# One program block for three stages, earlier padding rows, and W2's two parts side by side

### What does this kernel compute?

```python
x = x + attention(layernorm(x), Qw, Kw, Vw)
t = layernorm(x) @ W_in + b_in
probs = softmax(t @ W_gate + b_gate); topv, topi = top_k(probs, 2); topv /= sum(topv)
mid = relu(einsum('nd,edh->neh', t, W1) + b1)
eout = einsum('neh,ehd->ned', mid, W2) + b2
moe_out = einsum('ne,ned->nd', route, eout)
out = x + moe_out @ W_out + b_out
```

### Which lines change?

All stages stand in one program block, and waits on semaphores stand where a block's end stood before. The padding rows are written when unit 14 has been counted, 512 rows for each expert where 384 were written after unit 15; unit 15's scatter waits for them, where unit 16's did. W2's high and low part lie side by side in one tensor, so the high part of `mid` meets both in one matmul of 512 columns; the two halves of the sum are added by VectorE.

```diff
@@ one block @@
+        block = keep.enter_context(nc.Block())
...
-            block = ctx.enter_context(nc.Block())
@@ stage 1, padding rows @@
-                    elif it == ("place", NH - 1, 0):
+                    elif it == ("place", NH - 2, 0):
...
-                            sp.dma_start(xs[bass.ds(r, TS + P), :].rearrange("(p a) d -> p a d", p=P),
-                                         pad[:].unsqueeze(1).to_broadcast([P, TS // P + 1, ROW])).then_inc(padded, 16)
+                            sp.dma_start(xs[bass.ds(r, 2 * TS), :].rearrange("(p a) d -> p a d", p=P),
+                                         pad[:].unsqueeze(1).to_broadcast([P, 2 * TS // P, ROW])).then_inc(padded, 16)
...
-                        if u == NH:
+                        if u == NH - 1:
                             pool.wait_ge(padded, 16 * (E + 1))
...
-                        if it[1] == NH - 1:
+                        if it[1] == NH - 2:
                             dve.tensor_copy(pad_row[:], cnt[0:1, :]).then_inc(counted, 1)
@@ stage 2 @@
-            w2 = [[sb(f"w2{p}{k}", [P, HC, D], F32R) for k in "hl"] for p in range(2)]
+            w2 = [sb(f"w2{p}", [P, HC, 2, D], F32R) for p in range(2)]
...
-                sp.dma_start(xr[0][:], xs[0:TS, :].rearrange("(a q) d -> q a d", q=P)).then_inc(in_x[0], 16)
+                sp.wait_ge(pv_done, chunk0[NT])
                 sp.dma_start(b1s[0][:], b1d[0]).then_inc(in_b[0], 16)
                 sp.dma_start(b2s[0][:], rows_bcast(b2[0], P)).then_inc(in_b[0], 16)
+                sp.wait_ge(tables, 1)
+                sp.wait_ge(scattered, 16 * K2 * NT)
+                sp.dma_start(xr[0][:], xs[0:TS, :].rearrange("(a q) d -> q a d", q=P)).then_inc(in_x[0], 16)
...
-                for p in range(2):
-                    pool.wait_ge(e_stored[p], 32 * ((NTILES - p + 1) // 2))
...
+                act.wait_ge(pv_done, chunk0[NT])
...
-                                last = mm3(pe, ps_e[p][s][:, 0:D], [m[:, h, s * P:(s + 1) * P] for m in midT],
-                                           [w[:, h, :] for w in w2[p]], h == 0, h == HC - 1)
+                                mh, ml = (m[:, h, s * P:(s + 1) * P] for m in midT)
+                                pe.matmul(ps_e[p][s][:], mh, w2[p][:, h].rearrange("q k d -> q (k d)"),
+                                          start=(h == 0), stop=False)
+                                last = pe.matmul(ps_e[p][s][:, 0:D], ml, w2[p][:, h, 0, :], start=False,
+                                                 stop=(h == HC - 1))
...
-                keep_warm(pe, ps_e[0][0], 12)
+                keep_warm(pe, ps_o[0], 12)
...
                     for s in range(2):
                         r = dve.tensor_tensor(esb[p][:, s, :], ps_e[p][s][:, 0:D], b2s[p][:], ALU.add)
+                    r.then_inc(e_half, 1)
+                    dve.wait_ge(e_half, t + 1)
+                    for s in range(2):
+                        r = dve.tensor_tensor(esb[p][:, s, :], ps_e[p][s][:, D:2 * D], esb[p][:, s, :], ALU.add)
                     r.then_inc(e_out, 1)
@@ stage 3 @@
+                for p in range(2):
+                    sp.wait_ge(e_stored[p], 32 * ((NTILES - p + 1) // 2))
                 for h in range(NB):
                     load(h)
```

More of the change, by code:

```diff
@@ L414, in _ @@
                             r = sp.snap(sp.value_load(pad_row[0:1, e:e + 1], min_val=0,
-                                                      max_val=E * REGION - TS - P))
-                            sp.dma_start(xs[bass.ds(r, TS + P), :].rearrange("(p a) d -> p a d", p=P),
-                                         pad[:].unsqueeze(1).to_broadcast([P, TS // P + 1, ROW])).then_inc(padded, 16)
+                                                      max_val=E * REGION - 2 * TS))
+                            sp.dma_start(xs[bass.ds(r, 2 * TS), :].rearrange("(p a) d -> p a d", p=P),
+                                         pad[:].unsqueeze(1).to_broadcast([P, 2 * TS // P, ROW])).then_inc(padded, 16)
                         sp.dma_start(xs[E * REGION:E * REGION + TS, :].rearrange("(p a) d -> p a d", p=P),
@@ L987, in build_kernel @@
             e_full = sem("e_full")
+            e_half = sem("e_half")
             e_out = sem("e_out")
@@ L1077, in split_w2 @@
                         act.wait_ge(in_w2[p], 16 * (half(t) + 1))
-                    nc.scalar.copy(w2[p][0][:, 2 * q:2 * q + 2, :], w2r[p][:, 2 * q:2 * q + 2, :]).then_inc(w2_hi, 1)
+                    nc.scalar.copy(w2[p][:, 2 * q:2 * q + 2, 0, :], w2r[p][:, 2 * q:2 * q + 2, :]).then_inc(w2_hi, 1)
                 def rows_hi(t):
@@ L1180, in split_w2 @@
                     at = slice(2 * q, 2 * q + 2)
-                    dve.tensor_tensor(w2[p][1][:, at, :], w2r[p][:, at, :], f32(w2[p][0][:, at, :]),
+                    dve.tensor_tensor(w2[p][:, at, 1, :], w2r[p][:, at, :], f32(w2[p][:, at, 0, :]),
                                       ALU.subtract).then_inc(w2_lo, 1)
```

### What did one profiled run look like?

One profiled execution on the slowest core, in us unless ns is written; L12 is line 12 of the kernel. 1 busy time (PEld: TensorE's weight loads), 2 busy tenths in 40 slices (PEclk: granted clock), 3 DMA queues, 4 the chain that ended last, 5 costly groups with the idle time before them and its releaser, 6 DMA issues. The chain is left out here.

```text
span 1110.4 us, 22270 instructions
## 1 busy us (share of the span) xinstructions
PE 1055.9 (95%) x7543; PEld 984.9 (89%) x7543; DVE 872.3 (79%) x2261; ACT 549.9 (50%) x1218; POOL 211.2 (19%) x265
## 2 busy tenths in 40 slices
PE   7999999999999999999649999999999999999868
PEld 7888888888888888887549999999999999999858
DVE  6988888877777777676538888888888888888568
ACT  3444444434434444444216656666665665665334
POOL 1001111111111111101201222212222212212270
PEclk9999999999999999999869999999999999999979
DMA  3212111110111101001667676676676676676566
GB/s 94 76 49 67 58 59 58 45 53 24 53 48 39 39 29 44 29 21 39 153 138 248 220 243 223 217 247 223 216 248 225 215 245 226 208 245 233 171 227 228
DMA packets 117344, 153.33 MB, mean 138 GB/s; under 512 B 14941, under 2 KB 99103, under 8 KB 117281
## 3 DMA queue, kind: packets, MB, share of 16 engines
q1 hardware_dynamic: 110464, 135.71, 38.1%
q0 software_dynamic: 6816, 16.83, 4.2%
HBM read 123.85 MB, written 30.49 MB: 139 GB/s over the span
## 5 line engine op out<-in xcount | busy, mean ns | idle before, releaser
L1092 ACT ACTIVATE mid<-ps_h,b1s 128x256 f32<-128x256 f32 x312 | 132.2, 481 | 167.9 <-PE ps_h L41 163.4
L1058 POOL DMA_INDIRECT expert_rows<-esb,eidx x78 | 77.6, 995 | 364.5 <-DVE esb L1207 343.4
L533 ACT ACTIVATE scores<-scores,negm 128x512 f32<-128x512 f32 (+2 forms) x144 | 98.8, 687 | 80.6 <-DVE negm L816 80.6
L1193 DVE CAST midTh<-mid 128x512 fp32r<-128x512 f32 x156 | 72.2, 463 | 54.7 <-ACT mid L1092 54.7
L810 DVE CUSTOM_DVE_ANT_0 scores<-ps_s,causal 128x512 f32<-128x512 f32 (+2 forms) x144 | 92.8, 645 | 27.2 <-PE ps_s L41 17.4
L1195 DVE TENSOR_TENSOR midTl<-mid,midTh 128x512 fp32r<-128x512 f32 x156 | 109.6, 702 | 5.3
L486 POOL DMA_INDIRECT routed_rows<-trow,slot x64 | 62.8, 981 | 237.6 <-DVE slot L896 211.0
L696 PE MATMUL ps_o<-V,PT0h 128*128 128x512 f32 x272 | 102.7, 410 | 2.2 <-DVE PT0l L823 2.2
L696 PE MATMUL ps_o<-V,PT1h 128*128 128x512 f32 x256 | 97.3, 412 | 0.3 <-DVE PT1l L823 0.2
L39 PE MATMUL ps_e<-w20h,midTh 128*128 128x256 f32 x320 | 92.0, 288 | 0.0
L39 PE MATMUL ps_h<-xrTh,w10h 128*128 128x256 f32 x320 | 90.6, 283 | 1.4 <-DVE xrTl L1186 1.4
(11 more groups left out here) (237 smaller groups left out, 3330.7 us busy)
## 6 DMA issues: line engine op xcount, KB each, us to landing
scores<-in_L_ffn_W_dram SPq DMA_DIRECT2D x40, 1024.0 KB, 7.3
w1r<-in_L_ffn_W_dram SPq DMA_DIRECT2D x19, 1024.0 KB, 5.0
w2r<-in_L_ffn_W_dram SPq DMA_DIRECT2D x19, 1024.0 KB, 7.4
xr<-routed_rows SPq DMA_DIRECT2D x39, 257.0 KB, 2.8
yt<-expert_rows SPq DMA_DIRECT2D x16, 512.0 KB, 5.3
b2s<-in_L_ffn_b_dram SPq DMA_DIRECT2D x39, 128.0 KB, 3.1
xn<-in_L_attn_x_dram SPq DMA_DIRECT2D x16, 256.0 KB, 2.9
xres<-in_L_attn_x_dram SPq DMA_DIRECT2D x32, 128.0 KB, 2.6
```

What stands on the lines that cost most here:

```text
L533: nc.scalar.activation(p, p, ACT.Exp, bias=negm[:, i:i + 1], scale=SCALE, accum_out=lsum[:, i, c:c + 1]).then_inc(exp_done, 1)
L1058: pool.indirect_dma_start(yk, bass.IndirectOffsetOnAxis(ap=eidx[p][:, s:s + 1], axis=0), esb[p][:, s, :], None, bounds_check=K2 * S - 1, o ...
L1092: r = nc.scalar.activation(mid[:, h, :], ps_h[q % 2][:, k * TS:(k + 1) * TS], ACT.Relu, bias=b1s[p][:, h:h + 1])
L1193: dve.tensor_copy(midT[0][:, at, :], mid[:, at, :]).then_inc(mid_hi, 1)
```

### How long did it take before?

| what | before |
|---|---|
| median of 3 runs | 1112.51 us (1110.07 to 1112.74) |
| the profiled execution, its time and its span | 1112.23 us, 1110.4 us |
| TensorE busy, share of the span | 1055.9 us, 95% |
| VectorE busy | 872.3 us, 79% |
| ScalarE busy | 549.9 us, 50% |
| GpSimd busy | 211.2 us, 19% |
| TensorE busy in 565 to 575 us | 0.00 of 10 us |
| TensorE busy in 1040 to 1060 us | 11.90 of 20 us, granted clock 0.86 |
| TensorE busy in 1060 to 1065 us | 4.73 of 5 us, granted clock 0.55 |

### What was predicted before the run?

TensorE was taken to bound the kernel in the expert stage. From 1112.5 us, 4 (wider matmul), 10 (passage in) and 4 (passage out) came off, giving 1094.5; predicted 1094 us, range 1084 to 1105.

### What happened to the run time?

The kernel now needs 0.92% less time.

| what | after | ratio to before, 95% interval |
|---|---|---|
| median of 4 runs | 1101.20 us (1100.85 to 1101.42), before 1111.91 | 0.9908 [0.9892, 0.9924] |
| span of the profiled execution | 1099.2 us, before 1110.4 | |
| VectorE busy, share of the span | 900.2 us, 82% | |

The account below looks back on a forecast made before the run.

Parts of the forecast that it names:

- three terms: Wider W2 matmul in the expert stage, 4 us; passage into that stage, 10 us; passage out of it, 4 us.
- the third: Passage from the expert stage into the last stage: a gain estimated at 4 us.
- W2's high and low part side by side: Expert stage: three 256-column matmuls become one of 512 and one of 256, same columns, one instruction fewer; about 4 us gained.
- The reason: Expert stage: columns stay, one instruction goes; a pair's next starts 0.35 us later, where three matmuls take 0.357 us.
- The price: Expert stage: second pair of additions on VectorE, about 0.8 us a tile; VectorE about 11.2 us, under TensorE's 11.8.
- the feared way to a slower kernel: Expert stage: VectorE limits at 12.4 us a tile, costing 19.5 us against 14 gained; end 1118 us; chance of slower 0.07.
- The passage into the expert stage: First expert-row fetch waits only for tables and scatter: at best 14.0 us back, 10 counted.
- a lower clock: Start of the expert stage: TensorE may start at a lower clock, one reason for counting 10 us of 14.0.
- The passage out of it into the last stage: Loads no longer wait for a block end, GpSimd's additions start sooner, less 0.8 us for last additions: 4 us gained.
- GpSimd's additions start sooner: Start of the last stage: counted as a gain within the 4 us estimated for the passage out.

### Why was the prediction right and wrong?

The direction was right and 1101.2 us lay within 1084 to 1105, but only 10.7 us came where 18 were forecast. The kernel is faster because the expert stage starts 9.5 us earlier and runs 3.8 us shorter; the 6.0 us by which the last stage's loads came sooner were lost again, as that stage grew by 8.1 us while GpSimd's additions held VectorE up. Two of the forecast's three terms held; the third had the wrong sign, and that the time still fell into the range is the range's width and not a merit of the sum.

- W2's high and low part side by side, one matmul of 512 columns for two of 256, forecast 4 us: with the parts put back in two tensors alone, the kernel took 3.7 us longer, and from the first expert matmul to the one behind the last its trace shows 465.46 us against 461.60. The reason held as well: one instruction fewer in three, columns as before, pairs every 0.35 us where three matmuls took 0.357. The price held: two pairs of additions took 0.76 us each a tile, VectorE rose from 87 to 92% of the stage and still waited 0.70 us in a tile. So the feared way to a slower kernel, VectorE as the limit, didn't occur: TensorE stayed busy for 100 of 100 us.
- The passage into the expert stage, forecast 10 us of at most 14.0: the first expert matmul came 9.5 us earlier. The wait between the tile tables and the fetch of the first expert rows fell from 13.99 to 0.03 us, and 5.9 us were lost ahead of it, because the earlier padding ran beside unit 14's scatter and VectorE stood 8.15 us waiting for that scatter. With the padding alone put back to its old place that wait was 2.16 us, the kernel took 1103.8 us, and the first expert matmul still came 6.2 us earlier than before. So the move was worth about 2.6 us, and most of this term comes from the rest of the change there: no wait for a block's end, and loads and weight splits that start ahead of the fetch. One part of the forecast went the other way: it took something off in case TensorE started at a lower clock, but the granted clock was 1.00 at the start of the stage (570 to 575 us), where it had been 0.52 (575 to 580 us), and from fetch to first matmul it took 1.4 us less. So the closeness of 9.5 to 10 is in part luck.
- The passage out of it into the last stage, forecast 4 us: **this is the step that failed**, in the words "GpSimd's additions start sooner", counted as a gain. The loads of expert rows did start 6.0 us sooner after the last expert matmul. But GpSimd's additions of the bias b_out to the residual rows, which had waited for the block's end, now began at 1039.8 us and ran beside VectorE's first weighing (a token's expert rows scaled by their routing weights and added), and that instruction took 13.9 us where the median is 0.48; TensorE had no weighed rows to work on until 1060 us. The last stage grew from 50.2 to 58.3 us. The term was 2.1 us of loss (8.1 less 6.0), not 4 of gain.

The main cause of the missing gain is this meeting of two engines, and it is shown: with GpSimd's additions taken out, the kernel before took 1104.93 us and the kernel after 1087.85, so the change is worth 17.1 us where nothing collides, close to the 18 forecast. The additions cost the last stage 6.2 us before and 13.8 us after. With all additions kept, but each made to wait until VectorE has weighed the next pair, the kernel took 1089.6 us, 0.982 of the kernel before. A low granted clock is not the cause: without the additions it was only 0.64 to 0.68 over the first 10 us of the last stage too, and that stage took 44.6 us.

The hint stood in the trace of before: there 16 additions spanned 22.1 us beside VectorE's weighings, of which the longest took 1.55 us where the median was 0.47. That shows the collision and not its later size. The additions followed each other without a gap there too, so the lack of a gap alone doesn't explain why one weighing was held for 13.9 us after the change; that stays open.

The page "SBUF — State Buffer" of the Trainium skill says under "Who interferes with whom" that a VectorE instruction with two SBUF inputs contends with a GpSimd instruction that reads SBUF, and under "Summary: rules for kernel authors" that the second to issue blocks until the first finishes. The traces agree on who meets: the weighing, with its two large inputs in SBUF, was held up, while in the kernel before VectorE's subtractions and additions with one input in PSUM took 0.68 us beside GpSimd's additions and without them. On how long, the measurement differs: after the change the weighing was held past eleven further additions that began after it had, not to the end of one.

### What carries over to other kernels?

When a barrier goes, ask of each engine what it will now run beside, above all an engine off the critical path: a barrier can keep apart two engines that hold each other up. Look at the most that an instruction took, not only at its mean: 0.47 us in the median and 1.55 at most before was the sign of a collision that took 13.9 us after. And a transfer moved earlier to get it off one path may sit on another: the padding left the last scatter's way and came into unit 14's.

### What did the runs show of the hardware that was not expected?

A VectorE instruction of 0.48 us stood for 13.9 us until GpSimd had finished a run of additions of 1.25 us each; in the kernel with the padding back in its old place it was 13.8 us, and in the one with W2's parts in two tensors 13.1 us, so it is no single accident. In the kernel before, weighings beside the same additions took 0.9 to 1.55 us and the additions grew from 1.27 to about 1.45 us: there the two engines took turns, though the additions had no gap between them either. What decides whether VectorE gets its turn between two additions no run here settles.
